# Long convolution merged with its norm: queries in PSUM, Toeplitz blocks from the host, the norm on ScalarE

### What does this kernel compute?

```python
x = x + L1_attn(layernorm(x), ...)                      # state-space scan
x = x + L1_xattn(ctx, ctx, layernorm(x), ssm_kernel, D, 8)

def L1_xattn(k, v, q, ssm_kernel, D, head_dim):
    B, HD, L = k.shape                                  # 16, 128, 256
    H = HD // head_dim                                  # 16 heads of 8
    k_, v_, q_ = (t.reshape(B, H, head_dim, L) for t in (k, v, q))
    kv = einsum("bhil,bhjl->bijhl", k_, v_)
    y = irfft(rfft(kv, n=2 * L) * rfft(ssm_kernel, n=2 * L), n=2 * L)[..., :L]   # causal, along L
    out = y + kv * D[None, None, None, :, None]
    return einsum("bijhl,bhil->bjhl", out, q_)
```

### Which lines change?

The norm stage before the convolution goes, and its work moves into the convolution's block. There it goes by halves of a group (two sequences). ScalarE makes the inverse deviation by Ln and Exp, then the mean times it (four activations of one column per group), then the normalised rows; GpSimd pairs quarters 0, 2 and 3, VectorE quarter 1. TensorE turns the queries step by step between the matmuls of the convolution; VectorE reads them in PSUM, GpSimd from ScalarE's copy in `XT`. VectorE multiplies seven of the diagonals with the old query (five before), GpSimd the eight with the new (before also two of the old). The host lays out the Toeplitz blocks; they are loaded, and the skip is added to them by GpSimd, in the block of the norm before the scan. A pair of matmul outputs has one PSUM bank instead of two.

```diff
...
+            later[0](sp)
+        before((ahead_sync, later[1]))
...
-        AHEAD = 2
+        bank = [s.ps(f"bank{k}", [P, 512])[:, 0:CH * QB * PAIRS].rearrange("p (c n) -> p c n", c=CH) for k in range(4)]
+        turn_bank = [s.ps(f"turn_bank{k}", [P, 2 * D]) for k in range(4)]
...
-        def ahead_sync(sp):
-            sp.dma_start(hankel[:, :, :], bass.AP(tensor=kernels.tensor, offset=1,
-                                                  ap=[[1, P], [P + D, HEADS], [1, D]])).then_inc(in_, 16)
-            sp.dma_start(skip[:, :], D_skip.partition_broadcast(P)).then_inc(in_, 16)
-        def ahead_pool(pool):
-            for quarter in range(AHEAD):
-                pair_up(nc.gpsimd, quarter)
-        before((ahead_sync, ahead_pool))
...
+        def query_bank(k):
+            return turn_bank[(k + 2) % 4]
+        def weigh(eng, k, c, rows, d, query, x):
+            out = weighed[:, k % 2, :, d - query:HD - query, query:HD - d + query]
+            diagonal = bass.AP(tensor=out.tensor, offset=out.offset, ap=[out.ap[0], out.ap[1], [HD + 1, HD - d]])
+            return eng.tensor_tensor(diagonal, kv_rows[c][:, rows, at[d]:at[d] + HD - d],
+                                     x[:, :, query:HD - d + query], ALU.mult)
+        def in_order(convolve, query):
+            for quarter in range(QUARTERS):
+                first = {4: 0, 6: 1, 8: 2, 10: 3} if quarter == 0 else {8: 2 * quarter, 13: 2 * quarter + 1}
+                for h in range(3 if quarter == 0 else 0, HEADS):
+                    convolve(quarter * HEADS + h)
+                    if h in first and (quarter == 0 or quarter > 1):
+                        query(first[h])
...
-                pe.wait_ge(in_, 32)
-                for k in range(FLIPS):
-                    wait(pe, ready, 4 * (k - 3))
-                    for j in range(2):
-                        last = nc.tensor.matmul(bank[k % 4][:, j, :], anti[:, :],
-                                                hankel[:, 4 * k + 2 * j:4 * k + 2 * j + 2, :], start=True, stop=True)
-                    last.then_inc(flipped, 1)
-                for unit in range(UNITS):
+                def turn_back(h):
+                    wait(pe, added, h - 1)
+                    for i in range(2):
+                        for c in range(CH):
+                            last = nc.tensor.transpose(turn_bank[h % 2][:, i * D + c * P:i * D + (c + 1) * P],
+                                                       YT[:, c, 2 * h + i, :], ident[:, :])
+                    last.then_inc(y_turned, 1)
+                def turn_query(k):
+                    c, quarter = k % CH, k // CH
+                    pe.wait_ge(normed, GB * (quarter + 1))
+                    pe.wait_ge(added, HALVES)
+                    wait(pe, query_old, k - 3)
+                    wait(pe, q_kept, k - 3)
+                    for b in range(QB):
+                        last = nc.tensor.transpose(query_bank(k)[:, b * T:(b + 1) * T],
+                                                   xn[:, QB * quarter + b, c * P:(c + 1) * P], ident[:, :])
+                    last.then_inc(q_turned, 1)
+                def convolve(unit):
                     quarter, h = unit // HEADS, unit % HEADS
-                    if unit < FLIPS:
-                        pe.wait_ge(ready, 4 * (unit + 1))
                     pe.wait_ge(paired[quarter], 1)
                     wait(pe, kept, unit - 3)
                     here = slice(QB * quarter, QB * quarter + QB)
                     out = bank[unit % 4]
-                    low, high = kv[:, 0, here, h, :], kv[:, 1, here, h, :]
-                    n = QB * PAIRS
-                    nc.tensor.matmul(out[:, 0, 0:n], toeplitz[:, h, 0:P], low, start=True, stop=True)
-                    nc.tensor.matmul(out[:, 1, 0:n], toeplitz[:, h, P:D], low, start=True, stop=False)
-                    nc.tensor.matmul(out[:, 1, 0:n], toeplitz[:, h, 0:P], high, start=False, stop=True).then_inc(made, 1)
+                    low_half, high_half = kv[:, 0, here, h, :], kv[:, 1, here, h, :]
+                    nc.tensor.matmul(out[:, 0, :], toeplitz[:, h, 0:P], low_half, start=True, stop=True)
+                    nc.tensor.matmul(out[:, 1, :], toeplitz[:, h, P:D], low_half, start=True, stop=False)
+                    nc.tensor.matmul(out[:, 1, :], toeplitz[:, h, 0:P], high_half, start=False,
+                                     stop=True).then_inc(made, 1)
+                for h in range(6):
+                    turn_back(h)
+                convolve(0)
+                turn_back(6)
+                convolve(1)
+                turn_back(7)
+                convolve(2)
+                in_order(convolve, turn_query)
...
+                nc.scalar.preload_act_table_set(TABLES)
+                def normalise(g):
+                    part = slice(GB * g, GB * g + GB)
+                    act.wait_ge(aggregated, GB * (g + 1))
+                    nc.scalar.activation(lg[:, part], mv[:, part, 1], ACT.Ln, bias=eps[:, :]).then_inc(logged, 1)
+                    act.wait_ge(logged, g + 1)
+                    nc.scalar.activation(sd[:, part], lg[:, part], ACT.Exp, scale=-0.5).then_inc(rooted, 1)
+                    nc.scalar.activation(away[:, part], mv[:, part, 0], ACT.Copy, scale=-1.0).then_inc(rooted, 1)
+                    act.wait_ge(rooted, 2 * (g + 1))
+                    for t in range(GB * g, GB * g + GB):
+                        nc.scalar.activation(low[:, t:t + 1], away[:, t:t + 1], ACT.Identity,
+                                             scale=sd[:, t:t + 1]).then_inc(lowered, 1)
+                    act.wait_ge(lowered, GB * (g + 1))
+                    for b in range(GB):
+                        t = GB * g + b
+                        nc.scalar.activation(xn[:, t, :], X[:, t, :], ACT.Identity, bias=low[:, t:t + 1],
+                                             scale=sd[:, t:t + 1]).then_inc(normed, 1)
+                def keep(unit):
                     quarter, h = unit // HEADS, unit % HEADS
                     act.wait_ge(made, unit + 1)
-                    nc.scalar.activation(
-                        kv[:, :, QB * quarter:QB * quarter + QB, h, :],
-                        bank[unit % 4][:, :, 0:QB * PAIRS].rearrange("p c (b n) -> p c b n", b=QB),
-                        ACT.Copy).then_inc(kept, 1)
-            def step_of(k):
-                quarter, c = k // CH, k % CH
-                return c, slice(QB * HEADS * quarter, QB * HEADS * (quarter + 1)), HEADS * (quarter + 1)
-            def weigh(eng, k, c, rows, d, query):
-                out = weighed[:, k % 2, :, d - query:HD - query, query:HD - d + query]
-                diagonal = bass.AP(tensor=out.tensor, offset=out.offset, ap=[out.ap[0], out.ap[1], [HD + 1, HD - d]])
-                return eng.tensor_tensor(diagonal, kv_rows[c][:, rows, at[d]:at[d] + HD - d],
-                                         xt_rows[c][:, rows, query:HD - d + query], ALU.mult)
+                    nc.scalar.activation(kv[:, :, QB * quarter:QB * quarter + QB, h, :],
+                                         bank[unit % 4][:, :, :].rearrange("p c (b n) -> p c b n", b=QB),
+                                         ACT.Copy).then_inc(kept, 1)
+                def keep_query(k):
+                    c, quarter = k % CH, k // CH
+                    act.wait_ge(q_turned, k + 1)
+                    nc.scalar.activation(XT[:, c, QB * quarter:QB * quarter + QB, :],
+                                         query_bank(k)[:, :].rearrange("p (b t) -> p b t", b=QB),
+                                         ACT.Copy).then_inc(q_kept, 1)
+                normalise(0)
+                normalise(1)
+                keep(0)
+                normalise(2)
+                keep(1)
+                normalise(3)
+                keep(2)
+                in_order(keep, keep_query)
...
-                dve.wait_ge(in_, 32)
-                for k in range(FLIPS):
-                    dve.wait_ge(flipped, k + 1)
-                    for h in range(4 * k, 4 * k + 4):
-                        source = bank[k % 4][:, (h % 4) // 2, (h % 2) * D:(h % 2 + 1) * D]
-                        nc.vector.tensor_copy(toeplitz[:, h, P:D], source[:, P:D])
-                        nc.vector.scalar_tensor_tensor(toeplitz[:, h, 0:P], ident[:, :], skip[:, h:h + 1],
-                                                       source[:, 0:P], ALU.mult, ALU.add).then_inc(ready, 1)
-                for quarter in range(AHEAD, QUARTERS - 1):
-                    pair_up(nc.vector, quarter)
+                def update(h):
+                    part = slice(2 * h, 2 * h + 2)
+                    dve.wait_ge(y_turned, h + 1)
+                    nc.vector.tensor_tensor(X[:, part, :], X[:, part, :],
+                                            turn_bank[h % 2][:, :].rearrange("p (i d) -> p i d", i=2),
+                                            ALU.add).then_inc(added, 1)
+                    dve.wait_ge(added, h + 1)
```

(39 more changed lines are left out.)

### What does the profiler show before the change?

One profiled execution on the slowest core, in us unless ns is written; L12 is line 12 of the kernel. 1 busy time (PEld: TensorE's weight loads), 2 busy tenths in 40 slices (PEclk: granted clock), 3 DMA queues, 4 the chain that ended last, 5 costly groups with the idle time before them and its releaser, 6 DMA issues. The chain is left out here.

```text
span 1768.0 us, 21395 instructions
## 1 busy us (share of the span) xinstructions
PE 1403.2 (79%) x6824; PEld 1057.5 (60%) x6824; DVE 1040.9 (59%) x1522; ACT 741.9 (42%) x1616; POOL 702.1 (40%) x623
## 2 busy tenths in 40 slices
PE   3899999999996453305768888767179999999997
PEld 3788988989885222104323223357157888888886
DVE  5344444444443778787489999779955333333333
ACT  3344444444443664876555545324033332333221
POOL 2322333332210333280166556379734343434332
PEclk8999999999997785858789999889579999999999
DMA  6311122020002000000000000010110101010001
GB/s 185 78 49 30 20 49 48 0 47 0 0 0 69 18 1 0 0 0 6 8 1 1 0 0 0 14 35 1 49 49 1 49 1 49 1 49 0 0 0 48
DMA packets 38216, 42.17 MB, mean 24 GB/s; under 512 B 4880, under 2 KB 34496, under 8 KB 38016
## 3 DMA queue, kind: packets, MB, share of 16 engines
q1 hardware_dynamic: 38144, 41.30, 8.4%
HBM read 39.19 MB, written 2.10 MB: 23 GB/s over the span
## 5 line engine op out<-in xcount | busy, mean ns | idle before, releaser
L2036 POOL TENSOR_TENSOR moe_hidden_rest<-moe_hidden,moe_hidden_head 128x512 fp32r<-128x512 f32 x100 | 129.8, 1298 | 279.2 <-ACT moe_hidden_head L1977 279.2
L360 POOL TENSOR_TENSOR attn_probs<-attn_probs,attn_inverse_sums 128x512 f32<-128x512 f32 x64 | 66.7, 1042 | 352.7 <-DVE attn_inverse_sums L514 352.7
L2150 DVE TENSOR_TENSOR moe_scaled<-moe_silu,moe_value_bank 128x512 f32<-128x512 f32 x88 | 60.6, 688 | 237.5 <-PE moe_value_bank L1876 234.7
L2001 ACT ACTIVATE moe_silu<-moe_gate_bank 128x512 f32<-128x512 f32 x100 | 59.8, 598 | 303.1 <-PE moe_gate_bank L1876 303.1
L1535 POOL TENSOR_TENSOR s_u<-s_dx,s_b_rows 128x1024 f32<-128x1024 f32 x64 | 151.5, 2369 | 88.8 <-ACT s_b_rows L1506 84.8
L1563 DVE TENSOR_TENSOR_SCAN s_h<-s_decay,s_u 128x1024 f32<-128x1024 f32 x64 | 146.1, 2283 | 8.4 <-ACT s_decay L1515 8.3
L1464 PE MATMUL s_y_bank<-s_hc,all_ident 128*128 128x512 f32 x256 | 135.9, 656 | 2.5 <-ACT s_y L1496 1.5
L558 ACT ACTIVATE attn_probs<-attn_s_bank,attn_neg_max 128x128 f32<-128x128 f32 x256 | 90.6, 366 | 66.9 <-DVE attn_neg_max L507 66.9
L531 ACT ACTIVATE attn_probs_turned<-attn_t_bank 128x512 f32<-128x512 f32 x64 | 38.2, 597 | 167.1 <-PE attn_t_bank L398 167.1
L500 DVE TENSOR_SCALAR attn_keys<-attn_k_bank,attn_bk 128x512 f32<-128x512 f32 x64 | 48.0, 751 | 72.9 <-PE attn_k_bank L379 72.9
L1515 ACT ACTIVATE s_decay<-s_delta,s_a 128x508 f32<-128x508 f32 x128 | 82.4, 681 | 6.6 <-DVE s_h L1563 6.6
(11 more groups left out here) (336 smaller groups left out, 4102.2 us busy)
## 6 DMA issues: line engine op xcount, KB each, us to landing
moe_raw<-in_moe_gate SPq DMA_DIRECT2D x5, 640.0 KB, 4.0
moe_raw<-in_moe_value SPq DMA_DIRECT2D x5, 640.0 KB, 5.2
moe_raw<-in_moe_down SPq DMA_DIRECT2D x5, 640.0 KB, 7.0
all_x<-in_x SPq DMA_DIRECT2D x4, 512.0 KB, 5.5
all_y<-in_ctx SPq DMA_DIRECT2D x1, 2048.0 KB, 12.5
attn_codes<-in_L_attn_wq_codes SPq DMA_DIRECT2D x8, 256.0 KB, 2.5
attn_scales<-in_L_attn_wq_scales SPq DMA_DIRECT2D x32, 64.0 KB, 3.2
attn_codes<-in_L_attn_wk_codes SPq DMA_DIRECT2D x8, 256.0 KB, 3.9
```

The source lines that it names most:

```text
L360: nc.gpsimd.tensor_tensor(PR[:, j, :, :], PR[:, j, :, :], RS[:, j, :].unsqueeze(2).to_broadcast([P, GB, T]), ALU.mult).then_inc(probs_made, 1)
L2036: nc.gpsimd.tensor_tensor(HL[:, r, :], hidden[:, r, :], HH[:, r, :].bitcast(F32), ALU.subtract).then_inc(hl_made, 1)
```

### What were the times without the change?

| | |
|---|---|
| time, median of 3 (lowest to highest) | 1769.87 us (1767.92 to 1772.11) |
| profiled execution's own time; its span | 1769.8 us; 1768.0 us |
| TensorE busy | 1403.2 us (79%) |
| VectorE busy | 1040.9 us (59%) |
| ScalarE busy | 741.9 us (42%) |
| GpSimd busy | 702.1 us (40%) |
| mean granted clock of TensorE | 0.902 |
| norm before the scan, first to last instruction | 837.6 to 853.8 us |
| norm4 and convolution, first to last instruction | 1146.2 to 1270.7 us |

### What happened to the run time?

New time over old: 0.9959, so close to no change.

| | before | after |
|---|---|---|
| time, median of 7 runs each (lowest to highest) | 1770.4 us (1767.92 to 1772.11) | 1764.02 us (1761.74 to 1767.96) |
| ratio, with 95% interval | | 0.9959 (0.9939 to 0.9978) |
| span of the profiled execution | 1768.0 us | 1760.0 us |
| norm before the scan, first statistics to the first matmul behind it | 837.6 to 854.8 us | 834.4 to 856.6 us |
| norm and convolution, first instruction to end of the last reduction | 1146.2 to 1270.7: 124.4 us | 1146.1 to 1262.1: 116.0 us |

The kernel is 0.4% faster, 6.4 us by the medians; 17.4 us were forecast. By the two traces the convolution's stage gave 8.4 us of the 22 that were expected of it.

The account below looks back on a forecast made before the run. VectorE and GpSimd were taken to share the limit in the convolution's steady steps, behind a 47 us front. The convolution gains 22 us, the norm before the scan loses 5: 17 us less, 1752.5 us, range 1743 to 1763.

Parts of the forecast that it names:

- the 22 that were expected of it: Convolution with its norm: steps, earlier weighing and a shorter first step should together gain 22 us.
- The steady step: Convolution's steps: 7.8 us each instead of about 9.1, giving back 9 us over seven steps behind the first.
- VectorE's multiplies were put at 3.2 us: Steady step: seven multiplies, 1,792 columns, 2.4 us by columns, perhaps 3.2 as narrow ones cost more; with the reduction 7.7.
- GpSimd's eight: Steady step: GpSimd's eight multiplies lie between 5.7 us (a quarter of 22.79) and 8.4 us.
- the operand in PSUM: Steady step: VectorE takes queries from PSUM, priced from 512 columns with a PSUM operand at 0.688 us.
- The norm before the scan: Block before the scan: GpSimd's skip multiply and add, 2 x 4.7 us, end at 859 instead of 853.8: 5 us lost.
- ScalarE's longer norm: Convolution's front: ScalarE's norm, first quarter's eviction and PE's matmuls should end near 1181, just ahead of GpSimd's weighing.
- GpSimd was to weigh from 1182: Convolution's front: GpSimd pairs three quarters in about 35 us and can weigh from 1182 instead of 1193.
- The first step: Convolution's first step, behind the front: shortens by some 3 us.
- The gains named for the convolution: Convolution: weighing from 1182 instead of 1193, first step some 3 us shorter, steps giving 9 us; stated total 22 us.
- The step that failed is the front's: Convolution's front, 47 us before: no flip or barrier, GpSimd pairing three quarters, ScalarE's norm just ahead; weighing from 1182.
- The forecast of the slower side: Whole kernel: PSUM frees nothing, ScalarE's chain holds first step to 1192, skip's products take double: about 1775 us; slower 0.06.

### Why was the prediction wrong?

The main cause: VectorE's pair products of the second quarter took 33.6 us instead of the 7.2 us that the same 16 multiplies took before. They read both operands from SBUF, and they ran beside GpSimd, which now pairs three quarters without a pause and then weighs: one multiply stood 15.76 us while GpSimd ran 22 of its own, and the last ten took 3.5 us once GpSimd had stopped. One added wait, which keeps GpSimd silent for the rest of VectorE's multiplies, shortened the stage from 116.0 to 104.4 us, and the kernel took 1751.28 us, 0.9877 of the one before, against 0.9959 for the change itself. The stage before took 124.4 us, so of the 20 us that the merged convolution gives with this wait, 12 were lost without it.

Point by point:

- The steady step was forecast at 7.8 us instead of 9.1. That held: between the weighings at 1223.3 and 1254.4 us four steps took 31.0 us, 7.76 each. VectorE's multiplies were put at 3.2 us and took 3.3, the reduction 4.42 as before. GpSimd's eight were put between 5.7 and 8.4 us and took 6.43 to 6.46 where they waited for nothing else. Over the seven steps behind the first this gave 6.6 us of the 9 that were forecast, because the third step was held up (below), and 9.5 us with the one wait.
- That this comes from the operand in PSUM was assumed, and a run shows it: with VectorE's queries taken from SBUF and nothing else changed, a step took 12.0 us and the kernel 1782.77 us. The Trainium skill, page "SBUF — State Buffer", section "Who interferes with whom", says that a VectorE instruction with two SBUF inputs contends with a GpSimd instruction that reads SBUF, and that one with at most one SBUF input, outside certain performance modes, does not. The traces agree with it: 7.67 us for the seven multiplies with the queries in SBUF and 3.3 with them in PSUM.
- The norm before the scan was to lose 5 us to the skip's two GpSimd operations, and the first matmul behind the norm came 5.0 us later relative to it. The sum held, in part by luck: the operations began 12.9 us into the norm where 11.4 were forecast, and took 8.2 us where 9.4 were. When the convolution began, 3.1 us of the loss were left, as the scan in between took 1.9 us less; it took 1.7 to 1.9 us less in all five traces with the change than in the one of the kernel before, and why is not shown.
- ScalarE's longer norm and the first quarter's evictions were to end near 1181 us; they ended at 1179.0. GpSimd was to weigh from 1182; it did from 1179.8. Both held, and neither was what the first step waited for. The first step was also to shorten by some 3 us: from GpSimd's first weighing to the first reduction it was 9.4 us before, 20.9 us in the changed kernel, and 6.6 us with the one wait. The gains named for the convolution, 11 + 3 + 9, make 23 and not 22; that 1 us is not what failed.
- The step that failed is the front's: it gave GpSimd three quarters and ScalarE the norm, and it left the remaining quarter, on VectorE, out of the sum. Had it been put in at the 7.2 us that the trace before shows for the same 16 multiplies, it would have ended near 1171 and changed nothing: what was missing is what the two engines' pairing side by side costs. Before, only the last four of GpSimd's pair multiplies ran beside VectorE's, and the engines took turns; now 23 of them did, and behind them GpSimd's first weighings, and VectorE was kept out. The first reduction therefore began 54.5 us into the stage, and with the one wait 45.9 us. The second quarter's matmuls waited with it, and this cost another 2.8 us of VectorE's time at the third step, which the run with the wait does not show. The two, 8.7 and 2.8 us, make up the 11.6 us between the stage without the wait and with it.
- GpSimd's load was not the matter: with all four quarters on GpSimd, a third more for the engine that starts the steps, the kernel took 1755.03 us, 0.9889 of before.
- How the two engines take turns: with GpSimd waiting for each of its pair multiplies to end before the next, the engines alternated, no multiply stood longer than 1.46 us, and the kernel took 1752.64 us. So small gaps let VectorE in. A stream without gaps need not keep it out: in the kernel before, VectorE's first four pair multiplies took 0.69 to 1.08 us beside GpSimd's last four, which had no gaps. What decides is open. The Trainium skill, page "SBUF — State Buffer", section "SBUF: two separate sides", says that whoever starts first has the shared ports for the whole instruction while the other is blocked. In the changed kernel VectorE was blocked for 22 instructions and not one, and here the measurement decides.

The forecast of the slower side did not come: the PSUM operand did free the engines of each other, ScalarE's evictions ended at 1179.0 and not near 1192, and the skip's products took less than forecast and not twice as long. The stretch ahead of the scan's norm, where the change only takes two small set-up operations away, is 3.2 us shorter in the changed kernel's trace, most of it in the attention stage. It is 1.1 to 3.2 us shorter in all five traces with the change, but there is one trace of the kernel before, so how much of it belongs to the change stays open. It is not part of the reasons above, which rest on the lengths of the stages.

### What carries over to other kernels?

When GpSimd and VectorE share a job of elementwise products in SBUF, price VectorE's share against GpSimd's running stream and not by its time alone: it can be held over many of that engine's instructions, so give the two turns by a wait or leave the job to one engine; one operand of VectorE's in PSUM kept the two apart in the weighing, and was not tried in the pairing. When an engine gets more work without a pause, ask whose instructions will now run beside it. And a small share on the second engine belongs in the sum too, by the latest time at which it could end.

### What did the runs show of the hardware?

A multiply of 128x512 on VectorE with both operands in SBUF took about 0.7 us alone (0.67 in the run with the wait) and stood 15.76 us behind GpSimd's stream; in a second trace with the same front, that with VectorE's queries in SBUF, it stood 16.06 us. An addition of the same size with one operand in PSUM took 0.69 us beside that stream. The multiply was let in neither at the next GpSimd instruction nor after a fixed number: the second one stood 6.4 us more, mostly behind GpSimd's weighing. In the kernel before, the engines did alternate without gaps, in the pair multiplies where they met (1.08 us at most) and in the steps (1.29 us for a VectorE multiply of 128x448 against 0.96 with the query in PSUM). Gaps between GpSimd's multiplies made the engines alternate; what makes them alternate in one stream without gaps and not in another was not settled.
